# Packed down projection in the expert blocks, a reduction in place of a floor, and one transposed sum in the attention tiles

## The chip, the cores and the metric

One core of a Trainium2 chip runs the whole kernel in one launch. The metric is the device time of that launch in microseconds (us), median of several runs. The engines work side by side and meet at semaphores: TensorE (PE; its weight loads are PEld), VectorE (DVE), ScalarE (ACT), GpSimd (POOL), and SyncE (SP), which issues most transfers.

## The reference, cut to what matters

The input x is (4, 1024, 256): 4096 tokens of 256 values. With xn = layernorm(x), the output is x + attention(xn) + mixture(xn).

```python
# mixture: 8 experts, the best 2 of each token, hidden size F = 176, and one shared MLP of 352
g = silu(einsum('th,efh->tef', x, w_gate)) * einsum('th,efh->tef', x, w_up)
expert_out = einsum('tef,ehf->teh', g, w_down)
y = einsum('te,teh->th', cw, expert_out) + shared_mlp(x)

# attention: 16 heads of 16, 4 fine memories, sq = elu(q) + 1
a_f = einsum('bhsd,mhde->mbhse', sq, fine_memories)
n_f = einsum('bhsd,mhd->mbhs', sq, fine_memory_norms)
outs = a_f / clip(n_f, EPS)                       # the coarse one likewise, with summed memories
out_fine = (outs * softmax_over_memories(mean of n_f)).sum(0)
memory_output = p * out_fine + (1 - p) * out_coarse   # p: a small MLP on out_coarse
output = gate * memory_output + (1 - gate) * causal_linear_attention(q, k, v)
return output @ w_o.T
```

## The kernel before

The program has three stages, one after the other.

**Tokens** (`tokens_phase`): four rounds of 1024 tokens. Each normalizes, projects q, k and v, runs the shared MLP, chooses experts and scatters the rows by expert to DRAM. Beside this each round stages a quarter of the experts' weights in `mem_rows` and splits it into a high part (ScalarE's copy to F32R) and a low part (VectorE's difference): first the up weights, then the down weights (line 272 loads them, L535 and L780 split them). SP issues all this in the written order, so what stands behind line 272 in its queue waits for it.

**Experts** (`experts_phase`): 72 slots of 128 rows, each with one expert. TensorE's order is written out: in slot s it does the up products of s (six matmuls of 352 columns: two halves of H, three terms each, high*high, high*low, low*high, as line 85's `three`), transposes the rows of slot s+2 (two), does the down product of s-2 (`down`: two chunks of 88 hidden values, three terms, six matmuls of 256 columns), and transposes the hidden values h of s-1 (two, into `ps_h`). ScalarE does silu (L971), the high part of the rows (L959) and the high part of h (L976). VectorE multiplies (L1008, `h_sb`), takes the low part of the rows (L1011, `xb`), copies the result (L1000, `y_sb`) and takes the low part of h (L1015, `hb`). SP loads rows two slots and more ahead and stores results.

**Attention** (`attention_phase`): 32 tiles of 128 tokens, eight to a batch. The order is one list, `attention_order()`, which every engine walks, doing its own part of each item. In the iteration of tile i it has: scores(i), outT(i-2), coef and rest(i-1), coarseT(i), keys(i), oproj(i-2), state, hidden(i), fold, fine(i-1) in two halves, norms(i+1), values(i), gate(i), state, fold, local(i), rows(i-1). Of these the following matter here:

- norms: TensorE's products with the memories (L1360) go to `with_mem` by ScalarE (L1502: 256 fine columns, 32 coarse, 10 norms for each head pair). VectorE takes the floor EPS of the norms (L1596), their reciprocal (L1598), and `coarse` (L1601).
- rest: VectorE makes coarse * coef_c (L1633) and local minus that (L1637).
- fine: VectorE multiplies the fine columns by `coef` in two halves (L1650). GpSimd then sums the four memories in two steps (L1698, L1700) into `att` and adds `rest` (L1703).
- outT, oproj: TensorE transposes `att` (L1388: two), ScalarE copies it to `attT` (L1511), TensorE multiplies by w_o (L1392), and VectorE adds it to `total` (L1658).
- rows: ScalarE scales the gathered expert rows (L1494), GpSimd adds them (L1687, L1688) and issues the next gathers (L1673), three tiles ahead.

Loads of the next batch's q and v, four transfers of half a megabyte, are issued by SP in `load_ahead` behind one wait:

```python
since(sp, ready["local"], (b - 1) * NT if b > 1 else 1)
for kc in range(KC):
    sp.dma_start(sq_of[b % 2][:, kc, :], d["q"][b, :, kc, :]).then_inc(s_q[b % 2], 16)
for s in range(NS):
    sp.dma_start(v_of[:, b % 2, half(s), :, :], d["v"][b, :, half(s), :, :]).then_inc(s_v[b % 2], 16)
```

Of the kernel before, what the change touches and what calls it, by code (L numbers as in the profile page):

```python
# [44 lines left out]
FC = F // 2  # L45
G1 = H // 4
# [69 lines left out]
def tokens_phase(nc, d, c, w):  # L116

    with ExitStack() as scope:
# [11 lines left out]
        stage_w, stage_d = c["mem_rows"][:, 0:W_PIECE], c["mem_rows"][0:FC, 0:D_PIECE]  # L130
# [95 lines left out]
        def _(sp):  # L226
# [18 lines left out]

            def store_half(b, s, what):
                slot, _ = half_slot(b, s, what)
                sp.wait_ge(s_sum, b * NQ + 4 * s + (4 if what == "k" else 2))
                sp.dma_start(d[what][b, :, :, s * ST:(s + 1) * ST], halves[:, slot, :, :]).then_inc(s_hst[slot], 16)
# [13 lines left out]
            for b in range(B):  # L263
# [8 lines left out]
                sp.dma_start(stage_d, d["wd_all"][:, b * D_PIECE:(b + 1) * D_PIECE]).then_inc(s_std, 16)  # L272
# [164 lines left out]
        def _(act):  # L437
# [71 lines left out]
            for b in range(B):  # L509
# [24 lines left out]
                act.wait_ge(s_std, 16 * (b + 1))  # L534
# [300 lines left out]
def experts_phase(nc, d, c, w):  # L835

    with ExitStack() as scope:
# [4 lines left out]
        h_sb = [sb(f"h_sb{q}", [P, F]) for q in range(2)]  # L842
        hb = [[sb(f"hb{q}{i}", [FC, 2, P], F32R) for i in range(2)] for q in range(2)]
# [55 lines left out]
        def _(pe):  # L899
# [11 lines left out]
            def down(at_dn, n, q):  # L911
# [3 lines left out]
                for f in range(2):  # L915
                    cols = bass.ds(at_dn + f * H, H)
                    mm = three(pe, ps_y[q][:, 0:H], [hb[q][i][:, f, :] for i in range(2)],
                               [w["wd"][i][:, cols] for i in range(2)], f == 0, f == 1)
# [11 lines left out]
            for slot in range(SLOTS):  # L930
# [16 lines left out]
                down(at_dn, n, q)  # L947

                pe.wait_ge(s_h, n)
                for f in range(2):  # L950
                    mm = pe.transpose(ps_h[o][0:FC, f * P:(f + 1) * P], h_sb[o][:, f * FC:(f + 1) * FC],  # L951
                                      c["ident"][:, :])
                mm.then_inc(s_hT, 1)
            down(at[0][1], SLOTS + 4, 0)

        @block.scalar
        def _(act):
# [8 lines left out]
            def blocks(it):  # L966
                for u in range(UNROLL):
# [8 lines left out]
                    act.activation(hb[o][0][:, :, :], ps_h[o][0:FC, 0:2 * P].rearrange("p (k n) -> p k n", k=2),  # L976
# [6 lines left out]
        def _(dve):  # L983
# [4 lines left out]
            for i in range(2):  # L988
                ins = (dve.tensor_scalar(hb[0][i][:, :, :], c["ident"][0:FC, :].unsqueeze(1).broadcast_to([FC, 2, P]),
                                       0.0, None, ALU.mult))  # L990
# [11 lines left out]
            with dve.Fori(0, SLOTS // UNROLL) as it:  # L1002
                for u in range(UNROLL):
# [4 lines left out]
                    dve.tensor_tensor(h_sb[q][:, :], ps_up[q][:, F:2 * F], silu[q][:, :],  # L1008
# [6 lines left out]
                    dve.tensor_tensor(hb[o][1][:, :, :], ps_h[o][0:FC, 0:2 * P].rearrange("p (k n) -> p k n", k=2),  # L1015
                                      hb[o][0][:, :, :].bitcast(F32), ALU.subtract).then_inc(s_hl, 1)
# [131 lines left out]
NR = 7  # L1148
CH = P // 2
# [7 lines left out]
def attention_phase(nc, d, c, w):  # L1157

    with ExitStack() as scope:
# [15 lines left out]
        with_mem = [sb(f"with_mem{q}", [P, NP, WN]) for q in range(3)]  # L1175
# [14 lines left out]
        rest = sb("rest", [P, H])  # L1190
# [89 lines left out]
        def _(sp):  # L1280
# [20 lines left out]
            def load_ahead(b):  # L1301

                since(sp, ready["local"], (b - 1) * NT if b > 1 else 1)
                for kc in range(KC):
                    sp.dma_start(sq_of[b % 2][:, kc, :], d["q"][b, :, kc, :]).then_inc(s_q[b % 2], 16)
                for s in range(NS):
                    sp.dma_start(v_of[:, b % 2, half(s), :, :], d["v"][b, :, half(s), :, :]).then_inc(s_v[b % 2], 16)
# [24 lines left out]
        def _(pe):  # L1332

            def walk(items):
                for item in items:
# [49 lines left out]
                    elif what == "outT":  # L1385
                        since(pe, s_att, b * NT + t + 1)
                        for m in range(KC):
                            mm = pe.transpose(ps[:, m * P:(m + 1) * P], att[:, m * P:(m + 1) * P], c["ident"][:, :])  # L1388
# [80 lines left out]
        def _(act):  # L1469
            def walk(items):  # L1470
                for item in items:
# [28 lines left out]
                    if what == "norms":  # L1500
                        since(act, s_prod, b * KC * NT + KC * (t - 2))
                        act.activation(with_mem[(b * NT + t) % 3][:, j:NP:PP, :],  # L1502
# [29 lines left out]
        def _(dve):  # L1532
            link, links = chain(dve, s_pdve)
            link(dve.tensor_scalar(half_b2[:, :], c["b2"][:, :], 0.5, None, ALU.mult))
# [292 lines left out]
```

## Time and profile before

| | us |
|---|---|
| median of 3 runs | 682.98 (681.13 to 684.38) |
| the profiled execution | 683.04 |
| its span, first to last instruction | 681.2 |
| busy PE, DVE, ACT, POOL in the span | 601.6, 497.3, 352.3, 313.0 |
| expert stage, about | 217 to 384 |
| attention stage, about | 386 to 681 |

Times in rows are us from the span's start. The profiled execution is one run; the 1.84 us around its span belong to its time. Busy shares are means over stages that are limited by different engines, so they are to be read by stage. Matmuls overlap: the step from one start to the next is what one costs, not its duration.

### The profile page before, as it was taken

The page shows a single profiled execution, that of the slowest core. Times are in us where ns is not written, and L with a number is a line of the kernel's source. Part 1 is how long each engine was busy: PE and PEld are TensorE (multiplying, and loading weights), DVE is VectorE, ACT ScalarE, POOL GpSimd, SP SyncE. Part 2 cuts the span into 40 slices and gives each one's busy share as a digit, 9 for nine tenths or more (in the row PEclk, how much of TensorE's full clock was granted, in tenths as well). Part 3 has the DMA queues.
Part 4 walks back from the last instruction along what each step waited for, and adds up shares of the span by engine and source line. Part 5 has one row for each costly group of instructions (what it writes and reads, how often), then busy time and mean ns, then how long its engine had stood idle before and what let it go on. Part 6 is the DMA issues. An engine that isn't in the chain of part 4 may idle for free. (4 is left out here: it accounts for less than half of the span.)

```text
span 681.2 us, 23766 instructions
## 1 busy us (share of the span) xinstructions
PE 601.6 (88%) x8674; PEld 501.8 (74%) x8674; DVE 497.3 (73%) x1314; ACT 352.3 (52%) x870; POOL 313.0 (46%) x407
## 2 busy tenths in 40 slices
PE   1999999989995999999999699888798879888885
PEld 0787888878885999999999577666666657666663
DVE  3485466555774666666666668999888988999996
ACT  4539549548462444444444436565556565656552
POOL 2056074073274710000000216777768776877775
PEclk9999999999996999999999857999989998999997
DMA  8035547346165334444443332232623262323120
GB/s 306 34 111 217 173 140 260 102 155 251 58 256 192 114 116 149 147 150 145 154 145 120 118 113 102 65 96 65 222 65 96 65 221 67 96 65 96 35 65 32
DMA packets 60622, 88.20 MB, mean 129 GB/s; under 512 B 8364, under 2 KB 46476, under 8 KB 60524
## 3 DMA queue, kind: packets, MB, share of 16 engines
q1 hardware_dynamic: 50732, 66.22, 29.5%
q0 software_dynamic: 7520, 20.07, 9.0%
q8 instruction: 72, 1.18, 0.8%
q10 hardware_dynamic: 2272, 0.53, 0.4%
q14 instruction: 26, 0.21, 0.1%
HBM read 46.54 MB, written 40.24 MB: 127 GB/s over the span
## 5 line engine op out<-in xcount | busy, mean ns | idle before, releaser
L1673 POOL DMA_INDIRECT yg<-d_grouped_y,from_row x64 | 63.4, 990 | 15.5 <-issue 11.6
L1502 ACT ACTIVATE with_mem<-a_ring 128x340 f32<-128x340 f32 x128 | 47.7, 459 | 13.9 <-PE a_ring L1360 13.9
L976 ACT ACTIVATE hb<-e_h 88x256 fp32r<-88x256 f32 x72 | 27.5, 381 | 52.8 <-PE e_h L951 52.8
L87 PE MATMUL e_up<-wb,xb 128*128 x144 | 53.2, 370 | 1.4 <-DVE xb L994 1.4
L1008 DVE TENSOR_TENSOR h_sb<-e_up,silu 128x176 f32<-128x176 f32 x72 | 24.6, 342 | 36.0 <-ACT silu L971 36.0
L87 PE MATMUL e_y<-wd,hb 88*128 x146 | 48.9, 335 | 1.0 <-DVE hb L1015 1.0
L1610 DVE TENSOR_TENSOR probs<-a_ring,causal_s 128x256 f32<-128x256 f32 x128 | 45.0, 413 | 3.8 <-PE a_ring L1379 3.8
L88 PE MATMUL e_up<-wb,xb 128*128 x144 | 47.0, 326 | 0.0
L89 PE MATMUL e_up<-wb,xb 128*128 x144 | 46.9, 326 | 0.0
L822 POOL TENSOR_TENSOR ticks<-lane 128x1 f32<-128x1 f32 x4 | 2.2, 562 | 92.8 <-DVE slot_i L735 92.8
L971 ACT ACTIVATE silu<-e_up 128x176 f32<-128x176 f32 x72 | 22.9, 318 | 41.9 <-PE e_up L89 41.9
L88 PE MATMUL e_y<-wd,hb 88*128 x146 | 41.7, 286 | 0.0
L1392 PE MATMUL a_ring<-wo,attT 128*128 128x256 f32 x128 | 38.9, 431 | 3.0 <-ACT attT L1511 1.1
L89 PE MATMUL e_y<-wd,hb 88*128 x146 | 41.4, 283 | 0.0
L1511 ACT ACTIVATE attT<-a_ring 128x256 f32<-128x256 f32 x32 | 12.3, 384 | 56.0 <-PE a_ring L1388 56.0
L656 DVE TENSOR_TENSOR silu<-t_u,silu 128x512 f32<-128x512 f32 (+1 forms) x24 | 16.4, 685 | 33.6 <-ACT silu L467 14.5
L1596 DVE TENSOR_SCALAR rn<-with_mem 128x80 f32<-128x80 f32 x32 | 29.3, 914 | 15.9 <-ACT with_mem L1502 15.9
L1015 DVE TENSOR_TENSOR hb<-e_h,hb 88x256 fp32r<-88x256 f32 x72 | 30.3, 421 | 14.3 <-ACT hb L976 11.7
L830 POOL DMA_INDIRECT d_rows<-sqT,slot_i x32 | 34.5, 1077 | 11.9 <-issue 8.4
L830 POOL DMA_INDIRECT d_rows<-v,slot_i x32 | 34.2, 1070 | 12.1 <-issue 8.6
L1519 ACT ACTIVATE hid<-a_ring,b 64x128 f32<-64x128 f32 x32 | 11.6, 363 | 54.4 <-PE a_ring L1402 54.4
L1698 POOL TENSOR_TENSOR mem_rows<-mem_rows 128x512 f32<-128x512 f32 x16 | 20.3, 1271 | 38.1 <-DVE mem_rows L1650 38.0
(281 smaller groups left out, 2038.1 us busy)
## 6 DMA issues: line engine op xcount, KB each, us to landing
v<-d_rows SPq DMA_DIRECT2D x77, 128.0 KB, 2.1
d_grouped_y<-y_sb SPq DMA_DIRECT2D x73, 128.0 KB, 1.9
d_v<-v_half SPq DMA_DIRECT2D x8, 544.0 KB, 4.5
d_q<-halves SPq DMA_DIRECT2D x8, 512.0 KB, 3.1
d_k<-halves SPq DMA_DIRECT2D x8, 512.0 KB, 3.3
total<-d_base SPq DMA_DIRECT2D x8, 512.0 KB, 4.1
out<-total SPq DMA_DIRECT2D x7, 512.0 KB, 3.5
v<-d_v SPq DMA_DIRECT2D x6, 544.0 KB, 7.6
```

The lines of the kernel that those rows point to most:

```text
L87: pe.matmul(out, a[0], b[0], start=start, stop=False)
L88: pe.matmul(out, a[0], b[1], start=False, stop=False)
L89: return pe.matmul(out, a[1], b[0], start=False, stop=stop)
L830: pool.indirect_dma_start(d["rows"], bass.IndirectOffsetOnAxis(ap=slot_i[u][:, k, t:t + 1], axis=0), xn[u][:, t, :], None).then_inc(s_sc[u ...
L976: act.activation(hb[o][0][:, :, :], ps_h[o][0:FC, 0:2 * P].rearrange("p (k n) -> p k n", k=2), ACT.Copy).then_inc(s_hh, 1)
L1008: dve.tensor_tensor(h_sb[q][:, :], ps_up[q][:, F:2 * F], silu[q][:, :], ALU.mult).then_inc(s_h, 1)
L1015: dve.tensor_tensor(hb[o][1][:, :, :], ps_h[o][0:FC, 0:2 * P].rearrange("p (k n) -> p k n", k=2), hb[o][0][:, :, :].bitcast(F32), ALU.subt ...
L1392: mm = pe.matmul(ps[:, 0:H], attT[t % 2][:, m, :], c["wo"][:, m, :], start=(m == 0), stop=(m == KC - 1))
L1502: act.activation(with_mem[(b * NT + t) % 3][:, j:NP:PP, :], ps[:, 0:KC * WN].rearrange("p (m w) -> p m w", m=KC), ACT.Copy).then_inc(s_wit ...
L1596: link(dve.tensor_scalar(rn[:, :, :, :].rearrange("p g n r -> p g (n r)"), both[:, :, CC:], EPS, None, ALU.max))
L1610: dve.tensor_tensor(probs[:, j, :, :], ps[:, 0:4 * CH].rearrange("p (h i) -> p h i", i=CH), causal[:, :].unsqueeze(1).broadcast_to([P, 4, ...
L1673: pool.indirect_dma_start(yg[tile % GATHERS][:, k, :], None, d["grouped_y"], bass.IndirectOffsetOnAxis(ap=c["from"][:, k, tile:tile + 1], ...
```

## The change

1. **Down weights on 128 partitions.** The 176 hidden values are no longer two chunks of 88, but one of 128 and one of 48. The second chunk's 48 weight rows stand twice, at partitions 0 and 64. Staging takes four transfers in place of one, with packets of one row of 256 values.
2. **h in the same layout.** `h_sb` has 256 columns: 128 hidden values, then the other 48 at 0 and once more at 64 (the columns between are zero). So the transposed second chunk holds each value twice; ScalarE copies the high part of all, VectorE overwrites the second copy by its low part. Then one pair of matmuls (with the weights' high and low parts) does what three did, and `down` has five in place of six. VectorE's multiplication and its subtraction become two instructions each.
3. **Order.** The transposes of h stand ahead of `down` in a slot, not behind.
4. **Floor as a reduction.** `with_mem` gets 10 more columns that hold EPS; a maximum over pairs (`tensor_reduce`) takes the place of `tensor_scalar` with EPS.
5. **rest through TensorE.** `rest` gets a second buffer; `outT` transposes `att` and `rest` into the same bank, the second added to the first, and waits for both. GpSimd's add L1703 is gone.
6. **Loads one by one.** Each of `load_ahead`'s four transfers waits for one more tile's `local`.

```diff
+FT = F - P
+FD = P // 2
...
+            def stage_down(b):
+                to = stage_d.rearrange("p (e f n) -> p e f n", f=2, n=H)
+                source = d["wd_all"][:, b * D_PIECE:(b + 1) * D_PIECE].rearrange("p (e f n) -> p e f n", f=2, n=H)
+                head = P - FC
+                sp.dma_start(to[0:FC, :, 0, :], source[:, :, 0, :]).then_inc(s_std, 16)
+                sp.dma_start(to[FC:P, :, 0, :], source[0:head, :, 1, :]).then_inc(s_std, 16)
+                sp.dma_start(to[0:FT, :, 1, :], source[head:FC, :, 1, :]).then_inc(s_std, 16)
+                sp.dma_start(to[FD:FD + FT, :, 1, :], source[head:FC, :, 1, :]).then_inc(s_std, 16)
...
-                sp.dma_start(stage_d, d["wd_all"][:, b * D_PIECE:(b + 1) * D_PIECE]).then_inc(s_std, 16)
+                stage_down(b)
...
-                act.wait_ge(s_std, 16 * (b + 1))
+                act.wait_ge(s_std, 64 * (b + 1))
...
-                for f in range(2):
-                    cols = bass.ds(at_dn + f * H, H)
-                    mm = three(pe, ps_y[q][:, 0:H], [hb[q][i][:, f, :] for i in range(2)],
-                               [w["wd"][i][:, cols] for i in range(2)], f == 0, f == 1)
+                cols, tail = bass.ds(at_dn, H), bass.ds(at_dn + H, H)
+                three(pe, ps_y[q][:, 0:H], [hb[q][:, 0, :], hb_low[q][:, :]],
+                      [w["wd"][i][:, cols] for i in range(2)], True, False)
+                pe.matmul(ps_y[q][:, 0:H], hb[q][:, 1, :], w["wd"][0][:, tail],
+                          start=False, stop=False)
+                mm = pe.matmul(ps_y[q][:, 0:H], hb[q][:, 1, :], w["wd"][1][:, tail],
+                               start=False, stop=True)
                 mm.then_inc(s_dn, 1)
...
                 transposed((u + 2) % UNROLL, q)
-                down(at_dn, n, q)
 
                 pe.wait_ge(s_h, n)
                 for f in range(2):
-                    mm = pe.transpose(ps_h[o][0:FC, f * P:(f + 1) * P], h_sb[o][:, f * FC:(f + 1) * FC],
+                    mm = pe.transpose(ps_h[o][:, f * P:(f + 1) * P], h_sb[o][:, f * P:(f + 1) * P],
                                       c["ident"][:, :])
                 mm.then_inc(s_hT, 1)
+                down(at_dn, n, q)
...
-                    dve.tensor_tensor(h_sb[q][:, :], ps_up[q][:, F:2 * F], silu[q][:, :],
+                    dve.tensor_tensor(h_sb[q][:, 0:P], ps_up[q][:, F:F + P], silu[q][:, 0:P], ALU.mult)
+                    dve.tensor_tensor(h_sb[q][:, P:2 * P].rearrange("p (i n) -> p i n", i=2)[:, :, 0:FT],
+                                      ps_up[q][:, F + P:2 * F].unsqueeze(1).broadcast_to([P, 2, FT]),
+                                      silu[q][:, P:F].unsqueeze(1).broadcast_to([P, 2, FT]),
                                       ALU.mult).then_inc(s_h, 1)
...
-                    dve.tensor_tensor(hb[o][1][:, :, :], ps_h[o][0:FC, 0:2 * P].rearrange("p (k n) -> p k n", k=2),
-                                      hb[o][0][:, :, :].bitcast(F32), ALU.subtract).then_inc(s_hl, 1)
+                    dve.tensor_tensor(hb_low[o][:, :], ps_h[o][:, 0:P], hb[o][:, 0, :].bitcast(F32), ALU.subtract)
+                    low = hb[o][FD:FD + FT, 1, :]
+                    dve.tensor_tensor(low, ps_h[o][FD:FD + FT, P:2 * P], low.bitcast(F32),
+                                      ALU.subtract).then_inc(s_hl, 1)
...
-                since(sp, ready["local"], (b - 1) * NT if b > 1 else 1)
...
+                for i, (to, source, signal) in enumerate(pieces):
+                    since(sp, ready["local"], (b - 1) * NT + 1 + i)
+                    sp.dma_start(to, source).then_inc(signal, 16)
...
                         since(pe, s_att, b * NT + t + 1)
-                        for m in range(KC):
-                            mm = pe.transpose(ps[:, m * P:(m + 1) * P], att[:, m * P:(m + 1) * P], c["ident"][:, :])
+                        since(pe, s_rest, b * NT + t + 1)
+                        for x in (att, rest_of[t % 2]):
+                            for m in range(KC):
+                                first = x is att and m == 0
+                                mm = pe.matmul(ps[:, m * P:(m + 1) * P], x[:, m * P:(m + 1) * P], c["ident"][:, :],
+                                               start=first, stop=True, is_transpose=True,
+                                               skip_group_check=not first)
...
+            for x in with_mem:
+                link(dve.memset(x[:, :, WN:], EPS))
...
-                        link(dve.tensor_scalar(rn[:, :, :, :].rearrange("p g n r -> p g (n r)"),
-                                               both[:, :, CC:], EPS, None, ALU.max))
+                        link(dve.tensor_reduce(rn[:, :, :, :].rearrange("p g n r -> p g (n r)"),
+                                               both[:, :, CC:].rearrange("p g (two m) -> p g m two", two=2),
+                                               AX.X, ALU.max))
...
-                        since(dve, s_att, b * NT + t)
+                        rest = rest_of[t % 2]
+                        since(dve, ready["outT"], b * NT + t - 1)
...
-                        link(pool.tensor_tensor(att[:, :].rearrange("p (g n) -> p g n", g=NP),
-                                                part[:, :, 0, :], part[:, :, 1, :], ALU.add))
-                        since(pool, s_rest, b * NT + t + 1)
-                        pool.tensor_tensor(att[:, :], att[:, :], rest[:, :], ALU.add).then_inc(s_att, 1)
+                        pool.tensor_tensor(att[:, :].rearrange("p (g n) -> p g n", g=NP),
+                                           part[:, :, 0, :], part[:, :, 1, :], ALU.add).then_inc(s_att, 1)
```

## Rows read from the trace of the kernel before

**Rows 1.** Busy time by stretch; columns: stretch, length, each engine's busy us, clock, DMA.

```profile
221.00:384.00 163.00, 161.73 (x1143) 152.71 (x1142) 110.01 (x287) 70.24 (x214) 19.32 (x53) 1.00 0.44 136
...
585.00:652.00 67.00, 57.75 (x1609) 43.24 (x1607) 62.81 (x160) 39.21 (x113) 52.04 (x65) 1.00 0.25 75
```

**Rows 2.** Chain that ended last, shares of the span by line.

```profile
by line: issue 8.9%; POOL yg L1673 7.5%; POOL att L1703 3.1%; POOL total L1688 2.8%; POOL att L1700 2.8%; POOL yg L1687 2.7%; POOL mem_rows L1698 2.4%; POOL prod L1698 2.4%; PE a_ring L1392 0.9%; PE a_ring L1360 0.8%; POOL tick_a L1670 0.7%
```

**Rows 3.** Timeline of one expert slot; start, us, engine, line, operation.

```profile
302.31 0.38 PE L951 MATMUL e_h<-ident,h_sb 128*88 128x128 f32 x2
...
302.45 0.41 PE L87 MATMUL e_up<-wb,xb 128*128 x1
...
302.70 0.32 PE L88 MATMUL e_up<-wb,xb 128*128 x1
...
303.23 0.42 DVE L1015 TENSOR_TENSOR hb<-e_h,hb 88x256 fp32r<-88x256 f32 x1 [0.19 <-ACT hb L976]
...
303.50 0.38 PE L902 MATMUL e_x<-ident,v 128*128 128x128 f32 x2
...
303.79 0.38 PE L87 MATMUL e_y<-wd,hb 88*128 x1
...
304.01 0.28 PE L88 MATMUL e_y<-wd,hb 88*128 x1
...
304.05 0.34 DVE L1008 TENSOR_TENSOR h_sb<-e_up,silu 128x176 f32<-128x176 f32 x1 [0.40 <-ACT silu L971]
...
304.60 0.38 PE L951 MATMUL e_h<-ident,h_sb 128*88 128x128 f32 x2
```

**Rows 4.** Timeline of one steady attention tile: GpSimd, VectorE, TensorE.

```profile
626.11 1.27 POOL L1698 TENSOR_TENSOR prod<-prod 128x512 f32<-128x512 f32 x1 [1.14 <-DVE prod L1650]
...
634.49 1.27 POOL L1698 TENSOR_TENSOR mem_rows<-mem_rows 128x512 f32<-128x512 f32 x1 [1.14 <-DVE mem_rows L1650]
...
634.56 1.26 DVE L1596 TENSOR_SCALAR rn<-with_mem 128x80 f32<-128x80 f32 x1 [0.15 <-ACT with_mem L1502]
...
637.70 0.41 PE L1388 MATMUL a_ring<-ident,att 128*128 128x128 f32 x2 [1.06 <-POOL att L1703]
```

**Rows 5.** Single lines of VectorE: ns shortest/median/longest, first and last start.

```profile
L1596 DVE TENSOR_SCALAR rn<-with_mem x32: 201/1102/1259, 390.0 to 659.7; 128x80 f32<-128x80 f32 x32
...
L1598 DVE RECIPROCAL rn<-rn x32: 652/653/655, 390.2 to 661.0; 128x80 f32<-128x80 f32 x32
...
L1601 DVE TENSOR_TENSOR coarse<-with_mem,rn x32: 424/425/952, 390.9 to 661.7; 128x256 f32<-128x256 f32 x32
```

**Rows 6.** Timeline of a tile in which L1596 came ahead of L1698.

```profile
507.91 0.20 DVE L1596 TENSOR_SCALAR rn<-with_mem 128x80 f32<-128x80 f32 x1
507.95 1.29 POOL L1698 TENSOR_TENSOR prod<-prod 128x512 f32<-128x512 f32 x1 [1.60 <-DVE prod L1650]
...
508.84 0.69 DVE L1601 TENSOR_TENSOR coarse<-with_mem,rn 128x256 f32<-128x256 f32 x1
...
515.71 1.27 POOL L1698 TENSOR_TENSOR mem_rows<-mem_rows 128x512 f32<-128x512 f32 x1 [0.66 <-DVE mem_rows L1650]
```

**Rows 7.** A reduction on VectorE, by its line.

```profile
L1576 DVE TENSOR_REDUCE mw_m<-mw x1: 420/420/420, 400.9 to 400.9; 128x64 f32<-128x256 f32 x1
```

**Rows 8.** Attention tiles by L1698, and a stop of TensorE in the scores.

```profile
420.96 1.27 POOL L1698 TENSOR_TENSOR prod<-prod 128x512 f32<-128x512 f32 x1 [2.88 <-DVE prod L1650]
...
487.74 1.27 POOL L1698 TENSOR_TENSOR prod<-prod 128x512 f32<-128x512 f32 x1 [1.14 <-DVE prod L1650]
...
491.94 1.42 PE L1379 MATMUL a_ring<-halves,masked 32*64 32x64 f32 x62 [2.64 <-issue]
...
659.63 1.27 POOL L1698 TENSOR_TENSOR prod<-prod 128x512 f32<-128x512 f32 x1 [1.14 <-DVE prod L1650]
```

**Rows 9.** Token stage: ScalarE's wait for the down weights, and a wait after it.

```profile
  DMA mem_rows<-in_wd_all: 13.7, 4
...
147.06 2.08 ACT L452 ACTIVATE v<-v,shift,rstd 128x256 f32<-128x256 f32 x4 [4.68 <-POOL shift L813]
```

More of the change, by code:

```diff
@@ L129, in tokens_phase @@
         halves = c["halves"]
-        stage_w, stage_d = c["mem_rows"][:, 0:W_PIECE], c["mem_rows"][0:FC, 0:D_PIECE]
+        stage_w, stage_d = c["mem_rows"][:, 0:W_PIECE], c["mem_rows"][:, 0:D_PIECE]
         n_sg, n_su, n_sd = KC * (FS + E), KC * FS, len(SF) * H
@@ L841, in experts_phase @@
         silu = [sb(f"silu2{q}", [P, F]) for q in range(2)]
-        h_sb = [sb(f"h_sb{q}", [P, F]) for q in range(2)]
-        hb = [[sb(f"hb{q}{i}", [FC, 2, P], F32R) for i in range(2)] for q in range(2)]
+        h_sb = [sb(f"h_sb{q}", [P, 2 * P]) for q in range(2)]
+        hb = [sb(f"hb{q}", [P, 2, P], F32R) for q in range(2)]
+        hb_low = [sb(f"hb_low{q}", [P, P], F32R) for q in range(2)]
         y_sb = [sb(f"y_sb{q}", [P, H]) for q in range(2)]
@@ L975, in blocks @@
                     act.wait_ge(s_dn, n - 2)
-                    act.activation(hb[o][0][:, :, :], ps_h[o][0:FC, 0:2 * P].rearrange("p (k n) -> p k n", k=2),
+                    act.activation(hb[o][:, :, :], ps_h[o][:, 0:2 * P].rearrange("p (k n) -> p k n", k=2),
                                    ACT.Copy).then_inc(s_hh, 1)
@@ L987, in _ @@
                 link(dve.memset(h_sb[q][:, :], 0.0))
-            for i in range(2):
-                ins = (dve.tensor_scalar(hb[0][i][:, :, :], c["ident"][0:FC, :].unsqueeze(1).broadcast_to([FC, 2, P]),
-                                       0.0, None, ALU.mult))
+            dve.tensor_scalar(hb[0][:, :, :], c["ident"][:, :].unsqueeze(1).broadcast_to([P, 2, P]),
+                              0.0, None, ALU.mult)
+            ins = dve.tensor_scalar(hb_low[0][:, :], c["ident"][:, :], 0.0, None, ALU.mult)
             ins.then_inc(s_init, 1)
@@ L1148 @@
 NR = 7
+NR2 = 2 * (NM + 1)
 CH = P // 2
@@ L1173, in attention_phase @@
         valT = sb("valT", [P, 4, P])
-        with_mem = [sb(f"with_mem{q}", [P, NP, WN]) for q in range(3)]
+        with_mem = [sb(f"with_mem{q}", [P, NP, WN + NR2]) for q in range(3)]
         norm_bd = sb("norm_bd", [P, KC, PP, NM, 2])
@@ L1189, in attention_phase @@
         coef, coef_c = sb("coef", [P, NP, NM, 2]), sb("coef_c", [P, NH])
-        rest = sb("rest", [P, H])
+        rest_of = [sb(f"rest{q}", [P, H]) for q in range(2)]
         prod_of = [x.rearrange("p (g n e) -> p g n e", g=NP, n=NM)
@@ L1301, in load_ahead @@
             def load_ahead(b):
-                since(sp, ready["local"], (b - 1) * NT if b > 1 else 1)
[L1304 to L1307, printed above, removed]
+                pieces = [(sq_of[b % 2][:, kc, :], d["q"][b, :, kc, :], s_q[b % 2]) for kc in range(KC)]
+                pieces += [(v_of[:, b % 2, half(s), :, :], d["v"][b, :, half(s), :, :], s_v[b % 2]) for s in range(NS)]
+                for i, (to, source, signal) in enumerate(pieces):
+                    since(sp, ready["local"], (b - 1) * NT + 1 + i)
+                    sp.dma_start(to, source).then_inc(signal, 16)
             for h in range(2):
@@ L1501, in walk @@
                         since(act, s_prod, b * KC * NT + KC * (t - 2))
-                        act.activation(with_mem[(b * NT + t) % 3][:, j:NP:PP, :],
+                        act.activation(with_mem[(b * NT + t) % 3][:, j:NP:PP, 0:WN],
                                        ps[:, 0:KC * WN].rearrange("p (m w) -> p m w", m=KC),
@@ L1756, in build @@
             w["wb"] = [sb(f"wb{i}", [P, WUP], F32R) for i in range(2)]
-            w["wd"] = [sb(f"wd{i}", [FC, E * 2 * H], F32R) for i in range(2)]
+            w["wd"] = [sb(f"wd{i}", [P, E * 2 * H], F32R) for i in range(2)]
             tokens_phase(nc, d, c, w)
```

## The prediction

> **What bounds it now.** I read the busy time by stage first. In the expert stage TensorE is busy 161.73 of 163 us at the full clock; in a late stretch of the attention stage VectorE is, with 62.81 of 67 us [rows 1]. So two stages have two limits. The chain of waits, read second, puts the end mostly on GpSimd lines, with the add of `rest` at 3.1% [rows 2]. That label misleads: the timeline shows GpSimd idle before L1698 in each steady tile.
>
> The expert timeline shows one slot: 2.29 us from one pair of h transposes to the next [rows 3]. The stage holds 1143 matmuls, 16 to a slot, so 71.4 slots in 163 us, 2.28 each [rows 1]. Within the slot the up matmuls follow each other every 0.16 us (five steps from 302.70 to 303.50) and the down matmuls every 0.12 (five from 304.01 to 304.60). The second of each run, however, starts 0.25 and 0.22 after the first: each change from transposes back to products costs 0.09 to 0.10. And `down` starts at 303.79, 0.14 after VectorE's low part ended (303.23 + 0.42): it waits for the pair that was transposed behind the previous `down` [rows 3]. The stage is thus tight twice, on TensorE and on the loop of transposes, high part, low part and `down`.
>
> The attention timeline shows the steady tile: L1698 at 626.11 and at 634.49, 8.38 us apart, both released by VectorE's product. L1596 starts 0.07 behind L1698 and lasts 1.26 us, until L1698's 1.27 are over [rows 4]. L1596 takes from 201 to 1259 ns for one shape, median 1102; the reciprocal after it takes 652 to 655 each time, though GpSimd adds beside it [rows 5]. So L1596 is not slow, it is shut out while GpSimd works. VectorE is idle for only 0.15 before L1596, TensorE for 1.06 for the add L1703 [rows 4].
>
> **Expert stage, part by part.** The loop has 72 slots. Removed: one of six down matmuls. Moved: the h transposes go behind the x transposes, ahead of `down`. Added on VectorE: one multiplication and one subtraction more.
>
> TensorE alone, new: six up steps of 0.16 make 0.96 (the 0.25 is gone, as `down` stands ahead of them now); then the x pair to the h pair, between 0.14 (a pair and a step, 302.31 to 302.45) and 0.29 (302.31's counterpart with a wait, 303.50 to 303.79), I take 0.22; the h pair to `down` 0.14; then 0.22 and four of 0.12. Sum 2.02 us [rows 3]. The transposes load 128 columns for 88; no row prices those 40, they lie inside that 0.14 to 0.29.
>
> VectorE: 128x176 took 0.34 and 88x256 took 0.42 [rows 3], 1 ns a column, so 128 columns cost 0.29 and 96 cost 0.26. The two multiplications, `xb`, `y_sb` and two subtractions make 0.29 + 0.26 + 0.42 + 0.42 + 0.29 + 0.29 = 1.97. From the last up matmul (303.34) to the multiplication (304.05) is 0.71, from the last low part to `down` 0.14. So the next slot's `down` comes 2.82 after the last up matmul; from there to the last up matmul of the slot behind it are 0.22 + 4 x 0.12 + 5 x 0.16 = 1.50. That is 4.32 us for two slots, 2.16 each, if no two VectorE instructions overlap. Between 2.02 and 2.16 I take the middle, 2.09, as nothing in the rows favours an end. Gain 72 x (2.28 - 2.09) = **13.7 us** (8.6 to 18.7).
>
> One rule speaks against the middle: the Trainium skill, "VectorE: DVE Perf Modes", section "Two Vector instructions with no wait between them", holds an instruction that starts in another quarter of the partitions until all earlier ones have finished, and the new second subtraction starts at partition 64. No row here shows such a pair. By it the slot tends to 2.16, and the total to 651.4 us.
>
> The transposes moved ahead wait for h of the previous slot, which is ready by then: its multiplication starts 0.71 after that slot's last up matmul and takes 0.55. Behind them only `down` is queued, which wants their result a slot later.
>
> **Attention stage.** L1596 becomes a reduction of 160 columns to 80 on VectorE. The nearest row: 256 columns in 420 ns [rows 7]; by the column that is 0.26, all of it 0.42; I take 0.32. If it isn't shut out, the tile loses 1.26 - 0.32 = 0.94. What is late next: `coarse`, with both inputs in SBUF, now asks while L1698 still runs. One tile shows that case: there VectorE came first, `coarse` took 0.69, against a median of 425 ns [rows 5], and the tile took 7.76 (507.95 to 515.71) [rows 6]. So 8.38 - 0.94 + 0.27 = 7.71, and I take 7.7.
>
> The rest: GpSimd loses the add, so `outT` no longer has its 1.06 to wait. TensorE without that wait needs 8.38 - 1.06 = 7.32 for a tile, plus two more transposes, which at the pair's 0.14 to 0.29 make about 7.55: just below VectorE's 7.7. So the add's removal buys no more than this: TensorE can follow. `outT` also waits for `rest` now, which VectorE makes in the iteration before; the second buffer takes away VectorE's wait for the add. Behind `outT` stand `coarseT`, `keys`, `oproj`; their reader ScalarE gets attT some 0.2 later, covered by VectorE's next 7.7 us. From 420.96 to 659.63 are 28 tiles, 8.52 on average, so 28 x 0.68 = **19.0 us** against the steady 8.38 (tile 7.5 by TensorE alone: 24.6; 7.9: 13.4).
>
> The loads ahead: 28 x (8.52 - 8.38) = 4.0 us go to tiles that are not steady. In one, TensorE stands for 2.64 us in the middle of the scores, released by nothing that the profile shows ("issue") [rows 8]. That looks like a lack of instructions, and lines 1303 to 1307 issue four loads of half a megabyte together in this batch. If these do it, one load per tile should remove most: **3 us** (0 to 4). Behind the later pieces SP has only the next keys and the store of the first half, both due later still.
>
> The last two tiles gain one such port wait and one such add: 0.94 + 1.06 = **2 us** (1 to 2). Three memsets, of the columns that hold the floor, stand ahead of VectorE's first wait for ScalarE: nothing, or tenths.
>
> **Token stage.** One transfer becomes four on SP, 88 rows become 128, and two partial copies are added. ScalarE already waits 13.7 us in four rounds for it, 3.4 each. In each of the first three rounds ScalarE then waits some 4.68 for GpSimd's shift (one stands in [rows 9]), which covers a later landing; in the last round nothing does. Bounds 0, and 3 if the wait doubles; I take **+1**, as three of four are covered. The values' store queued behind it waits at most as long.
>
> **Sum.** -13.7 - 19.0 - 3 - 2 + 1 = -36.7. The profiled execution took 683.04 us (span 681.2), which is the median of the runs (682.98) within 0.1. 683.04 - 36.7 = **646.3 us**. Ends of this case: -18.7 - 24.6 - 4 - 2 = -49.3, so 634; and -8.6 - 13.4 - 0 - 1 + 3 = -20, so 663.
>
> **Rivals.**
> - The reduction is shut out like L1596. For it: no row shows a reduction beside GpSimd's adds. Against: the one-input reciprocal keeps its 652 to 655 [rows 5]. Then the tile takes 8.38 + 0.12, 28 tiles cost 3.4, and the tail gives 1: -13.7 + 3.4 - 3 - 1 + 1 = -13.3, **669.7 us**. The Trainium skill, "SBUF — State Buffer", section "SBUF: two separate sides", gives the shut-out to VectorE operations in a two-port mode or with two SBUF inputs, and "VectorE: DVE Perf Modes" lists no such mode for the reduction; by that this rival falls.
> - The loop through VectorE keeps the expert slot at 2.28: the matmul is saved and `down` waits instead. For it: `down` waits already [rows 3], and VectorE gets two instructions more. Against: the pair comes a whole `down` earlier, and even 1.97 without overlap gives 2.16. Total -23, **660 us**.
> - Slower: each of the 12 spaced loads starves TensorE by itself. The stalled tile and its successor took 20.21 (487.74 to 507.95) [rows 6, 8] where two steady ones take 16.76: 3.45 each, 41.4 for twelve, less the 4.0 already there. -13.7 - 19.0 - 2 + 1 + 37.4 = +3.7, **686.7 us**. It decides from the eleventh load on. Against: key, base and output transfers of the same size go out one at a time already, and 28 tiles hold only 4.0 us above the steady time.
>
> **Chances.** Forecast 0.80, reduction shut out 0.11, expert slot kept 0.06 (its time lies inside the range), loads 0.03. The range is the forecast's own ends, 634 to 663; it leaves out the first and third rival, and little else. About 0.5% (3.4 us) is what a measurement can tell from no change. All cases but the last are faster by more: 0.95; same 0.02, slower 0.03, for the last, which lies near the edge.
>
> **What would show it.** Right: the expert slot at 2.02 to 2.16 with the second up matmul 0.16 behind the first; L1596's successor at 0.26 to 0.42 in every tile, with L1698 beside it; `coarse` near 0.69; a tile of 7.5 to 7.9; no "issue" of over 2 us at the scores. Wrong: a reduction of over 1 us, `down` idle for the low part in each slot, TensorE waiting for `rest`, or ScalarE's wait for the down weights far above 3.4.

## The result and the profile after

The changed kernel takes 672.39 us (668.48 to 673.54, ten runs) against 681.58 (679.05 to 684.38, ten runs) before: a ratio of 0.9863, interval 0.9836 to 0.9889. The forecast of 646.3 (634 to 663) missed: the gain is 9.2 us where 36.7 were forecast. The profiled execution's span is 671.6 us, against 681.2.

Where the 9.6 us of the two spans come from can be read off four marks. The first pair of h transposes starts at 220.65 (before 220.58): the token stage costs nothing. From there to the last pair it is 153.66 us, before 160.80: 7.1 less. From the second tile's first sum on GpSimd to the last but two, 28 tiles, it is 239.03 us, before 238.67: **nothing**. The rest, 2.9 us, lies where the attention stage begins and ends.

Timeline of the changed kernel, the marks in it; start, us, engine, line, operation:

```profile
220.65 0.64 PE L965 MATMUL e_h<-ident,h_sb 128*128 128x128 f32 x2
...
374.31 0.38 PE L965 MATMUL e_h<-ident,h_sb 128*128 128x128 f32 x2
...
412.00 1.27 POOL L1728 TENSOR_TENSOR prod<-prod 128x512 f32<-128x512 f32 x1 [1.14 <-DVE prod L1680]
...
651.03 1.28 POOL L1728 TENSOR_TENSOR prod<-prod 128x512 f32<-128x512 f32 x1 [1.60 <-DVE prod L1680]
```

So the tile still takes 8.54 us, and yet the step on VectorE does what was forecast. The lines of the reduction and of `coarse`, ns shortest/median/longest (before in [rows 5]):

```profile
L1624 DVE TENSOR_REDUCE rn<-with_mem x32: 319/320/323, 383.6 to 651.6; 128x80 f32<-128x160 f32 x32
...
L1630 DVE TENSOR_TENSOR coarse<-with_mem,rn x32: 424/425/912, 384.6 to 652.6; 128x256 f32<-128x256 f32 x32
```

0.32 us in all 32 tiles, where it was 1.10. The shut-out is gone. What moved is the bound. Busy time of the same two stretches as in [rows 1] (the columns are those), and the chain that ended last:

```profile
221.00:380.00 159.00, 152.62 (x1077) 145.14 (x1075) 120.80 (x436) 64.32 (x215) 20.58 (x54) 0.99 0.46 141
585.00:651.00 66.00, 60.18 (x1692) 45.65 (x1684) 58.00 (x159) 38.57 (x110) 45.16 (x56) 1.00 0.23 67
```

```profile
PE 23%; DVE 7%; issue 7%; ACT 5%; ACTq 0%; DVEq 0%
```

VectorE was busy for 94% of the late stretch and is now for 88%; TensorE went from 86% to 91%. No line of GpSimd is left in the chain. TensorE sets the tile, and its timeline shows how:

```profile
629.65 0.44 PE L1412 MATMUL a_ring<-ident,att 128*128 128x128 f32 x2
...
637.15 0.44 PE L1412 MATMUL a_ring<-ident,att 128*128 128x128 f32 x2
...
644.12 0.80 PE L1400 MATMUL a_ring<-halves,masked 32*64 32x64 f32 x50
645.80 0.37 PE L1400 MATMUL a_ring<-halves,masked 32*64 32x64 f32 x14 [0.88 <-issue]
646.10 0.44 PE L1412 MATMUL a_ring<-ident,att 128*128 128x128 f32 x2
```

The first of these tiles takes 7.50 us (629.65 to 637.15), as worked out. The second takes 8.95: after 50 of the scores' 64 matmuls TensorE stands, and no wait explains it ("issue", time in which the engine waited for nothing that the profile shows). TensorE's waits over the 28 tiles, first before, then after; us in total, times, longest:

```profile
PE a_ring L1388 <- POOL att L1703: 15.9, 17, 1.1
PE a_ring L1379 <- issue: 8.1, 7, 2.6
```

```profile
PE a_ring L1400 <- issue: 14.2, 13, 2.9
...
PE a_ring L1412 <- issue: 1.3, 1, 1.3
PE a_sums L1487 <- issue: 0.7, 1, 0.7
PE a_ring L1440 <- issue: 0.7, 1, 0.7
```

The wait for GpSimd's add is gone, and the stops at the scores have nearly doubled, from 7 to 13; three more stand at other lines. Some were there before, in place of that wait: it stood in 17 of the 28 tiles only. In one of the tiles called steady above [rows 4], the kernel before had this:

```profile
627.34 0.46 PE L1379 MATMUL a_ring<-halves,masked 32*64 32x64 f32 x25
628.60 0.70 PE L1379 MATMUL a_ring<-halves,masked 32*64 32x64 f32 x39 [0.80 <-issue]
629.31 0.41 PE L1388 MATMUL a_ring<-ident,att 128*128 128x128 f32 x2
```

A stop of 0.80 in the scores, and then `outT` starts without its wait of 1.06. The tile took 8.38 all the same.

**What the stops are.** The trace records each packet that brings instructions: 72 of 16 KB on one queue, in both kernels. Between 411 and 651 us the changed kernel has 15 places where TensorE pauses by over 0.4 us from one start to the next in the middle of one line's matmuls (the before kernel 8), leaving out those at the lower clock. Each of the 15, and each of the 8, ends 1.2 to 1.5 us after such a packet has landed. Their places are set by a count: between the ends of successive stops of the 15 the trace holds 767, 1280, 769, 511, 1280, 256, 513, 767, 513, 1280, 767, 1280, 256 and 1024 instructions of TensorE (weight loads, matmuls and waits), each within 3 of a whole multiple of 256, and in each of these stretches as many packets land as there are multiples (3, 5, 3, 2 and so on, 44 in all). In the kernel before it is the same. So a stop stands where one block ends and the next has only just come, whatever line is there. For the stop that ends at 645.80, this is the queue in the half microsecond from 642.5 (packets, MB, share of the DMA engines' time):

```profile
q1 hardware_dynamic: 133, 0.14, 78.0%
q8 instruction: 1, 0.02, 20.3%
```

The packet starts 2.8 to 3.3 us ahead of the stop's end, while the loads and stores of SP's queue (the first row) take 78% of the DMA engines' time. TensorE has run out of instructions, and the next block comes too late. The Trainium skill, "Runtime: NRT & Kernel Launch", section "Instruction fetch mechanics", has engines fetch their instructions in blocks of 16 KiB, 256 instructions, each through a DMA queue of its own; the packets agree. It calls the cost of passing from block to block mostly hidden; here it is not, with stops of up to 2.9 us, and the measurement decides.

**The expert stage** gained half of its forecast. VectorE's waits there (221 to 380 us):

```profile
DVE h_sb L1023 <- ACT silu L986: 22.1, 53, 2.6
...
DVE y_sb L1015 <- DMA d_grouped_y<-y_sb: 5.9, 8, 1.6
```

The second row is new (before, VectorE waits for no store in this stage): in eight slots the copy of the result waits for the store of the result two slots earlier, from the same of two buffers. The median slot takes 2.08, the mean of the 71 steps between pairs 2.16.

### The profile page after: what moved, and what is told of

Read it like the earlier page. It is cut to its first block and busy times, and to the rows that moved or that the text cites. A ratio compares the mean times of both kernels' runs of the same rounds, so it can differ in the third digit from the quotient of the medians.

```text
span 671.6 us, 23842 instructions
## 1 busy us (share of the span) xinstructions
PE 595.0 (89%) x8665; PEld 498.8 (74%) x8665; DVE 490.3 (73%) x1461; ACT 346.0 (52%) x870; POOL 288.0 (43%) x375
## 5 line engine op out<-in xcount | busy, mean ns | idle before, releaser
L1703 POOL DMA_INDIRECT yg<-d_grouped_y,from_row x64 | 62.7, 980 | 15.5 <-issue 11.6
L89 PE MATMUL e_up<-wb,xb 128*128 x144 | 50.8, 353 | 1.4 <-DVE xb L1009 1.4
L90 PE MATMUL e_up<-wb,xb 128*128 x144 | 47.1, 327 | 0.0
L91 PE MATMUL e_up<-wb,xb 128*128 x144 | 47.0, 326 | 0.0
L1023 DVE TENSOR_TENSOR h_sb<-e_up,silu 128x128 f32<-128x128 f32 x72 | 21.0, 292 | 28.7 <-ACT silu L986 22.1
L1728 POOL TENSOR_TENSOR mem_rows<-mem_rows 128x512 f32<-128x512 f32 x16 | 20.3, 1271 | 47.9 <-DVE mem_rows L1680 47.9
L1015 DVE COPY y_sb<-e_y 128x256 f32<-128x256 f32 x73 | 30.7, 421 | 9.5 <-DMA d_grouped_y<-y_sb 5.9
L914 PE MATMUL e_x<-ident,v 128*128 128x128 f32 x148 | 29.1, 280 | 7.3 <-PEq L120 7.2
L1418 PEld LDWEIGHTS a_ring<-wo,attT 128*128 128x128 f32 x128 | 23.4, 204 | 12.6 <-DVE probs L1639 7.9
L1728 POOL TENSOR_TENSOR prod<-prod 128x512 f32<-128x512 f32 x16 | 20.3, 1271 | 28.8 <-DVE prod L1680 28.8
L89 PE MATMUL e_y<-wd,hb 128*128 x73 | 27.3, 374 | 3.5 <-DVE hb L1035 3.4
L1520 ACT ACTIVATE yg<-yg,cw 128x256 f32<-128x256 f32 x64 | 30.3, 552 | 0.0
```

What stands on the lines that cost most here:

```text
L89: pe.matmul(out, a[0], b[0], start=start, stop=False)
L90: pe.matmul(out, a[0], b[1], start=False, stop=False)
L91: return pe.matmul(out, a[1], b[0], start=False, stop=stop)
L914: mm = pe.transpose(ps_x[q][:, kc * P:(kc + 1) * P], xg[j_buf][:, kc * P:(kc + 1) * P], c["ident"][:, :])
L1015: dve.tensor_copy(y_sb[q][:, :], ps_y[q][:, 0:H]).then_inc(s_y, 1)
L1418: mm = pe.matmul(ps[:, 0:H], attT[t % 2][:, m, :], c["wo"][:, m, :], start=(m == 0), stop=(m == KC - 1))
```

## The experiments

All times are medians of the runs of one kernel; 672.39 is the changed kernel. The runs were taken in three groups, in which the kernel before had 682.30 us (e1 to e4), 682.06 (e5 to e8) and 680.27 (e9 to e12), and 681.58 beside the changed kernel; so 2 us between kernels of different groups say little.

**e1: the scores in half the instructions.** Masking q in place of k by the head's parity leaves the products as they are, but two heads now share one weight load and one matmul of twice the columns.

```diff
-  act.activation(masked[j][:, :, half], skT[:, :, half], ACT.Copy,
+  act.activation(masked[:, :, j, half], sq_of[b % 2][:, :, half], ACT.Copy,
                  scale=c["parity"][:, j:j + 1]).then_inc(s_mask, 1)
...
-  for i in range(4):
+  for m in range(KC):
...
-  mm = pe.matmul(to[q][h * CH:(h + 1) * CH, i * CH:(i + 1) * CH],
-                 masked[r][rows, m, of], sq_of[b % 2][rows, m, of], start=True, stop=True)
+  mm = pe.matmul(to[q][h * CH:(h + 1) * CH, 2 * m * CH:2 * (m + 1) * CH].rearrange("p (r n) -> p r n", r=2),
+                 skT[rows, m, of], masked[rows, m, :, of], start=True, stop=True)
```

> The scores in half the instructions: the parity mask is put on q in place of k, so that the two heads of a row group share one weight load and one matmul of 128 columns (32 matmuls of 64 columns become 16 of 128, as written; each is two instructions of either kind on TensorE). Same columns, same result. Theory (TensorE runs out of instructions, and the fetch of the next block is late): the stops inside the scores go, the tile goes from 8.5 to VectorE's 7.7, 28 tiles x 0.8 = 22 us less, about 650 us (645 to 660), with fewer instruction blocks fetched (about 43 in place of 50 between 400 and 660 us). Rival (the stops at the scores are a wait for a bank, a mask or a transfer that the profile names wrongly): the stops stay, 670 to 673 us.

652.39 us (652.16 to 655.70): 20.0 less than the changed kernel; ratio to before 0.9582, interval 0.9539 to 0.9626. TensorE's waits over its 28 tiles, and its instruction packets:

```profile
PE a_ring L1415 <- issue: 4.9, 13, 0.6
...
PE a_ring L1402 <- issue: 2.7, 3, 1.3
```

```profile
q8 instruction: 64, 1.05, 0.7%
```

Eight blocks fewer for 64 instructions less in each of 32 tiles (2048, so 256 to a block), and 14.2 us of stops inside the scores have become 2.7. The first row, up to 0.6 behind the scores, is new; its cause stays open. The matmuls themselves are no quicker: the tiles free of stops take 7.62, against 7.50. The stops that went account for only part of the 20.0, though. The clock is the other part: over the 28 tiles the granted clock (the third number from the end) is 0.97 in the changed kernel and 1.00 in e1, where no stop is followed by a lower one.

```profile
412.00:651.00 239.00, 211.52 (x5660) 161.34 (x5654) 201.94 (x557) 133.51 (x377) 158.11 (x196) 0.97 0.33 99
```

```profile
410.00:630.00 220.00, 199.60 (x4760) 147.54 (x4756) 201.34 (x557) 133.15 (x376) 159.71 (x196) 1.00 0.34 106
```

**e2: e1 with empty instructions**, put behind the output projection.

```diff
+  for _ in range(64):
+      pe.nop(nofuse=True)
```

> As e1_merge, and 64 empty instructions on TensorE in each tile, behind the output projection: the number of TensorE's instructions is that of the changed kernel again, the number of matmuls and weight loads that of e1_merge. Theory (instruction supply): the stops come back and most of what e1_merge gains is lost, 660 to 675 us, blocks fetched as in the changed kernel. Rival (the matmuls or their weight loads themselves are what costs): within 3 us of e1_merge, and the stops stay away. If the empty instructions cost time by themselves, TensorE is idle right behind the output projection and not at the scores.

652.95 us, with 64 blocks: the trace holds none of the empty instructions. It tells nothing of the question and repeats e1.

**e6: e1 with waits as empty instructions.** Two waits for a count long reached fold into one instruction, so 32 in each of four places make 16 instructions there.

```diff
+  def idle(pe):
+      for _ in range(32):
+          pe.wait_ge(s_mask, 1)
```

> e1_merge with 64 more instructions of TensorE in each tile that do no work (waits for a semaphore that is long there; 16 each in the key transposes, the output projection, the hidden layer and ahead of the local sum). Its instructions are as many as the changed kernel's again, its matmuls and weight loads as few as e1_merge's. Theory (instruction supply): about 50 blocks are fetched between 400 and 660 us in place of 42, the stops at the scores or the values come back, 660 to 680 us. Rival (fewer matmuls and loads are what helped): 42 to 50 blocks make no odds, 652 to 656 us. If the empty instructions cost time of their own, TensorE is idle where they stand, and not at the scores and values.

830.76 us, beyond either case. The blocks are 72 again, but the empty instructions cost time of their own: (830.76 - 652.39) / 2048 = 87 ns each, and in that is a lower clock (0.80 in the mean over the profiled run, 0.97 in e1). TensorE's waits stand where they are put, at the hidden layer and the output projection:

```profile
PE a_ring L1439 <- issue: 31.6, 28, 1.3
PE a_ring L1427 <- issue: 29.3, 29, 1.2
```

So this one doesn't decide either, and the number of instructions was not varied with the work left as it was. The next one comes at the same question from another side.

**e9: the values in half the instructions, the scores untouched.** Left out: half of the heads are multiplied by another head's values.

```diff
-  for n_done, g in enumerate((0, 2, 1, 3)):
+  for g in range(2):
...
-  mm = pe.matmul(to[h][VC * i:VC * i + HE, g * CH:(g + 1) * CH], v_of[of, b % 2, t, 4 * g + i, :],
-                 probs[of, pair, 2 * m + r, :], start=True, stop=True)
+  mm = pe.matmul(out[:, :, g, :], v_of[of, b % 2, t, 4 * g + i, :],
+                 probs[of, pair, r:4:2, :], start=True, stop=True)
```

> The changed kernel with its scores as they are, but the values' products in half the instructions: one weight load and one matmul of 128 columns take the place of two with 64 (left out: half of the heads are multiplied by another head's values). The columns are as many, the instructions as few as in e1_merge, the scores' 64 matmuls and loads untouched. Theory (instruction supply): the stops at the scores go although nothing there was changed, 650 to 658 us, about 42 blocks between 400 and 660 us. Rival (the scores' own matmuls, loads, banks or masks make the stops): the stops at the scores stay, 668 to 673 us.

650.40 us (649.49 to 653.37), with 64 blocks. Of the waits of TensorE over 28 tiles the row of the scores:

```profile
PE a_ring L1400 <- issue: 1.8, 3, 1.0
```

Not one instruction of the scores was changed, and their stops fell from 14.2 us to 1.8. The rivals that put the cause into the scores (their banks, masks or weight loads) fall with this, and with the count of 256.

**e10: the kernel before, with the scores of e1.**

> The kernel before with the scores of e1_merge and nothing else. Theory (before, VectorE and GpSimd set the tile at 8.38 and most stops of TensorE hid under its wait for the add): little, 674 to 681 us, the steady tile stays at 8.38. Rival (the stops cost the kernel before the same as the changed one): 20 us less, about 662 us.

680.72 us against 680.27 beside it; ratio 1.0, interval 0.9973 to 1.0026. TensorE's wait for the add, 15.9 us over 28 tiles before, is longer here:

```profile
PE a_ring L1391 <- POOL att L1706: 24.6, 22, 1.5
```

Before, VectorE and GpSimd held the tile at 8.38: time that TensorE no longer stood for instructions it waited for the add, and the stops that went had cost nothing that can be measured.

**e4: part 5 undone in the changed kernel** (GpSimd adds `rest` again, from one buffer).

```diff
-  since(pe, s_rest, b * NT + t + 1)
-  for x in (att, rest_of[t % 2]):
...
+  for m in range(KC):
+      mm = pe.transpose(ps[:, m * P:(m + 1) * P], att[:, m * P:(m + 1) * P], c["ident"][:, :])
...
+  pool.tensor_tensor(att[:, :], att[:, :], rest[:, :], ALU.add).then_inc(s_att, 1)
```

> The changed kernel with its part 5 undone: GpSimd adds the rest again and outT transposes two tiles. If the add's wait of about 1 us in a tile was only a cover for the stops of TensorE (theory), it hides them again and the time is 672 to 680 us, with the wait for GpSimd at outT back and fewer microseconds of 'issue' at the scores. If part 5 frees TensorE as the prediction had it (about 0.8 us a tile), it is 690 us or more.

668.47 us (666.87 to 669.15): 3.9 *less* than the changed kernel, and also less than either case expected. TensorE's waits over nearly the same 28 tiles:

```profile
PE a_ring L1409 <- POOL att L1727: 9.0, 15, 1.0
...
PE a_ring L1435 <- issue: 5.2, 2, 3.4
PE a_ring L1400 <- issue: 4.5, 7, 1.2
```

The wait is back, and the stops at the scores fell from 14.2 to 4.5, with 5.2 in two stops at the values. So with the stops in place, taking the add from GpSimd gained nothing; whether it lost 3.9 is at the edge of what can be told, as the two ratios to the kernel before, 0.9800 (0.9760 to 0.9840) and 0.9863 (0.9836 to 0.9889), just overlap.

**e12: part 4 undone in the changed kernel.**

```diff
-  link(dve.tensor_reduce(rn[:, :, :, :].rearrange("p g n r -> p g (n r)"),
-                         both[:, :, CC:].rearrange("p g (two m) -> p g m two", two=2), AX.X, ALU.max))
+  link(dve.tensor_scalar(rn[:, :, :, :].rearrange("p g n r -> p g (n r)"),
+                         both[:, :, CC:WN], EPS, None, ALU.max))
```

> The changed kernel with part 4 undone (the floor by tensor_scalar), TensorE's stops in place. With the stops gone part 4 was worth 15.2 us (e7 against e5). Theory (TensorE's stops and VectorE's shut-out partly cover each other): part 4 is worth less here, 2 to 10 us, 674 to 682 us. If it is worth as much as there: 687 us or more.

675.17 us, with a spread of 669.14 to 678.65: 2.8 us more, but the ratio to before, 0.9897 (0.9817 to 0.9977), takes in the changed kernel's 0.9863. So with the stops in place no gain from part 4 can be told, and it is far from the 15.2 us that e7 shows below.

**e3: four buffers for the expert results.**

```diff
-  y_sb = [sb(f"y_sb{q}", [P, H]) for q in range(2)]
+  y_sb = [sb(f"y_sb{q}", [P, H]) for q in range(UNROLL)]
```

> The changed kernel with four buffers for the expert results (y_sb) in place of two. Theory (the eight slots of 2.3 us and more in the expert stage wait for the store of the result before the last, 5.9 us in all): those waits go, the mean slot goes from 2.16 to about 2.09, 4 us less (2 to 6), about 668 us. Rival (VectorE's own chain of instructions sets these slots, and the wait is only where it shows): no change, 672 us.

666.18 us: 6.2 less. The first pair of h transposes starts at 218.66, the last at 366.52: 71 steps of 2.083, where the prediction had 2.09. The waits for the store are gone. Two slots of its timeline:

```profile
300.04 0.38 PE L965 MATMUL e_h<-ident,h_sb 128*128 128x128 f32 x2
...
300.37 0.29 DVE L1023 TENSOR_TENSOR h_sb<-e_up,silu 128x128 f32<-128x128 f32 x1 [0.37 <-ACT silu L986]
...
300.58 0.25 DVE L1024 TENSOR_TENSOR h_sb<-e_up,silu 128x96 f32<-128x96 f32 x1
...
301.40 0.28 DVE L1033 TENSOR_TENSOR hb_low<-e_h,hb 128x128 fp32r<-128x128 f32 x1
...
301.70 0.29 DVE L1035 TENSOR_TENSOR hb<-e_h,hb 48x128 fp32r<-48x128 f32 x1
...
302.17 0.38 PE L965 MATMUL e_h<-ident,h_sb 128*128 128x128 f32 x2
...
302.99 0.33 PE L89 MATMUL e_up<-wb,xb 128*128 x1
303.15 0.32 PE L90 MATMUL e_up<-wb,xb 128*128 x1
...
304.17 0.38 PE L965 MATMUL e_h<-ident,h_sb 128*128 128x128 f32 x2
```

Slots of 2.13 and 2.00 follow each other here. L1024 starts 0.08 before L1023 has ended; L1035, which begins at partition 64, starts 0.02 after L1033 has, and gets no such overlap. The Trainium skill, "VectorE: DVE Perf Modes", section "Two Vector instructions with no wait between them", holds an instruction that starts in another quarter of the partitions until all earlier ones have finished: the trace agrees, at a cost of some 0.1 us. That cost did not bring the slot to 2.16, as the other pairs go on overlapping.

**e5: e1 and e3 together.**

> e1_merge and e3_y4 together. If the two causes are separate (the stops at the scores in the attention stage, the waits for the store in the expert stage), their gains add: 672.4 less 20.0 less 6.2, about 646 us (644 to 649). If they are one cause or get into each other's way, 650 us or more.

648.27 us (646.48 to 649.96), ratio to before 0.9492, interval 0.9442 to 0.9543. The two gains, 20.0 and 6.2, add up to 26.2; together they give 24.1. This is the fastest version, and near the forecast for the change. Its 28 tiles take 220.55 us (407.67 to 628.22), 18.1 less than before.

**e7, e8, e11: the three attention parts undone, one at a time, with most stops out of the way.** The edits of e7 and e8 are those of e12 and e4; that of e11:

```diff
+  since(sp, ready["local"], (b - 1) * NT if b > 1 else 1)
   for i, (to, source, signal) in enumerate(pieces):
-      since(sp, ready["local"], (b - 1) * NT + 1 + i)
```

> e5_merge_y4 with part 4 undone (the floor by tensor_scalar). If the reduction is worth what the prediction gave it once TensorE's stops are away, the tile is 8.4 again and the time 660 to 670 us, 14 us or more above e5_merge_y4. If part 4 is worth little in any case, within 4 us of e5_merge_y4.

> e5_merge_y4 with part 5 undone (GpSimd adds the rest). Theory: in the changed kernel the add was no loss, since TensorE's stops hid under its wait (e4: 668.5 against 672.4); with the stops gone its wait shows, 3 to 12 us above e5_merge_y4, with TensorE waiting for GpSimd at outT. Rival: two transposes more cost TensorE as much as the wait, within 3 us of e5_merge_y4 or below it.

> e5_merge_y4 with part 6 undone (the four loads ahead issued together). If spacing them is worth the 3 us (0 to 4) of the prediction, 650 to 652 us; if it is worth nothing, 647 to 649 us; if the stops at the batch edges come from other loads there (queries and base), those stops are there in both.

| undone | with the stops, on 672.39 | with few stops, on 648.27 |
|---|---|---|
| part 4, the reduction | 675.17: +2.8 | 663.48: +15.2 |
| part 5, rest through TensorE | 668.47: -3.9 | 657.30: +9.0 |
| part 6, loads one by one | not run | 650.45: +2.2 |

The floor is back to a median of 405 ns and a longest of 1243 in e7; in e8 `outT` waits for GpSimd again:

```profile
L1627 DVE TENSOR_SCALAR rn<-with_mem x32: 201/405/1243, 375.2 to 638.5; 128x80 f32<-128x80 f32 x32
```

```profile
PE a_ring L1412 <- POOL att L1730: 18.4, 21, 1.4
```

The runs of e11 (648.70 to 651.84) overlap those of e5 and were taken in another group, so part 6 is at the edge of what can be told.

## Why the prediction was wrong

- **Where it failed.** The step is "the add's removal buys no more than this: TensorE can follow", with "28 x (8.52 - 8.38) = 4.0 us go to tiles that are not steady". The need of TensorE, 7.55, was right for a tile without stops (7.50). But it was taken from one steady tile's time less its wait for GpSimd, 1.06, as though every tile held that wait and no stop. The wait stood in 17 of 28 tiles, 15.9 us or 0.57 a tile; in steady tiles too a stop could take its place. An estimate from the rows of before would have been 8.52 - 0.57 + 0.23 (the two more transposes, as in the prediction) = 8.18 us, above VectorE's 7.7. With the wait removed the stops stand on the path and are more (e4 shows them go down when the wait comes back), so that 239 us of tiles stayed 239. The 19.0 us were there: without most stops, in e5, the 28 tiles gain 18.1, and e7 and e8 show parts 4 and 5 at work. In the changed kernel they were given back as stops and as the lower clock behind the long ones.
- **The mechanism was named, but tied to the wrong cause.** The stop at the scores was read as "a lack of instructions" [rows 8] and laid to the four loads alone, worth 3 us, and in a rival to each spaced load by itself. The count of 256 shows where the stops stand, and e1 and e9 show that most go when TensorE takes 64 instructions fewer in a tile, loads unchanged. That loads make single stops longer is likely but was not varied in the changed kernel: in the two longest, 2.2 and 2.9 us, the last matmul ahead of the stop starts at 480.7 and 550.8, the packet only after it (480.9 and 551.7), and SP's queue takes 90% of the DMA engines' time from 480 to 481 and 99% from 549 to 550, with the spaced loads of q and v in it. So the sign "no issue of over 2 us" missed too.
- **The expert stage's 13.7 came as 7.1.** The slot itself came as sized (2.09; 2.083 in e3), in part by luck, as 2.09 was the middle of two bounds taken for want of a reason for either. Left out was the store: a shorter slot meets a result buffer that is not yet free. That row stood at nothing before, since a slot of 2.28 covered it. The second up matmul follows after 0.16 in one slot and 0.26 in the next, not after 0.16 always.
- **Right:** the reduction is not shut out (0.32 beside L1728), so that rival falls. The down weights in four transfers cost next to nothing, less than the 1 us taken: ScalarE waits 14.9 us in four rounds where it waited 13.7 [rows 9].
- **Half right:** `coarse` does get slower, but in 12 of 32 tiles (over 0.5 us) and not in every one; its median stays 0.425. What stands beside the longest, 0.91 from 636.18, is not L1728, which ended at 636.01, but GpSimd's second sum L1730 (636.09 to 636.81).
- **What stays open:** e1 and e9 take matmuls and weight loads away together with their instructions. The instructions alone were not varied, as e2 and e6 failed at it; that the late blocks are the cause rests on the packets' times, the count of 256 and e9. Why a block is so late that TensorE runs dry, and how far loads delay it, no run settles.
- **The tail**, sized at 2, gave some 1 us: from the last but two of the first sums to the end it is 20.5 us, before 21.6.

## What to carry to other kernels

When a wait is taken out, look at what the waiting engine does when it doesn't wait, in the very tiles that count as steady: stops and a wait can take turns, "issue" in some tiles and the wait in others, and the price of the stops becomes visible only when the wait is gone. Before taking a tile's wait as what its engine can spare, add up the wait over all tiles. For stops that no wait explains, count the engine's instructions from one to the next. On TensorE count instructions as well as columns: small matmuls that share a weight load or a moving operand can be joined at the same number of columns. And with every slot that gets shorter, ask of each buffer whether the transfer that frees it fits into the new slot.

## What was not expected of the hardware

- TensorE's instruction blocks can be late on straight-line code. All 15 stops in the changed kernel stand a whole number of blocks of 256 instructions apart (within 3) and end 1.2 to 1.5 us after a block has landed, the packet itself taking 0.9 to 1.7. Over the 260 us from 400 on it takes 50 blocks, one in 5.2 us, so the mean rate leaves room for a packet; the scores and the values, with 128 instructions in under 1 us each, are the dense parts, and taking half the instructions out of either (e1, e9) removes most stops.
- A long stop costs twice. In the changed kernel TensorE stands for 2.22 us in the scores, and in the 7 us from 483 on the granted clock is 0.55 in the mean, so mostly at the lower of its two levels, 1.2 in place of 2.4 GHz; the output projection takes 1.97 us for its usual 1.10. Behind the stop of 2.9 us the clock is 0.76 (second row of the windows).

```profile
483.13 0.49 PE L1400 MATMUL a_ring<-halves,masked 32*64 32x64 f32 x7 [2.22 <-issue]
...
485.31 1.97 PE L1418 MATMUL a_ring<-wo,attT 128*128 128x256 f32 x4
```

```profile
483.00:490.00 7.00, 6.87 (x88) 5.25 (x88) 4.80 (x13) 1.71 (x5) 1.92 (x3) 0.55 0.18 54
554.00:561.00 7.00, 7.00 (x145) 5.59 (x147) 4.72 (x13) 3.02 (x9) 1.98 (x2) 0.76 0.15 43
```

- Waits that are long fulfilled are not free on TensorE: at the hidden layer of e6 it stands 31.6 us for 28 groups of 16 such instructions, 71 ns each; the 87 ns above hold the lower clock too.
